# Storing the key pages before the value pages, with fewer filler products and two earlier gathers, in a paged attention kernel

### Which function is being tuned?

```python
w = weights[conditions]
x = x + einsum('bct,bcd->bdt', x, w)

q, k, v = project(x, Wq), project(x, Wk), project(x, Wv)
q, k = rope(rms(q), pos), rope(rms(k), pos)            # pos = kv_lens + t
blk, off = block_tables[b, pos // 16], pos % 16
k_blocks = k_blocks.at[blk, :, off, :].set(k)          # sequences may share pages: the last write stands
v_blocks = v_blocks.at[blk, :, off, :].set(v)
k_all, v_all = k_blocks[block_tables], v_blocks[block_tables]
scores = where(allowed(window=128), qg @ k_all * SCALE, -inf)
x = x + (softmax(scores) @ v_all) @ Wo
```

### What was edited?

ScalarE stores all three key parts, then all three value parts, where it alternated before. GpSimd issues the two gathers of `get_base(0)` before it waits for the fill, and all twelve first row writes stand together after it. GpSimd issues the rewritten-key gather of group 0 before the cached-value gather, which waits for a value part. Four counts of unused products go down: 6 to 5 and 3 to 2 ahead of the pipeline, 3, 3 to 2, 2 in its first two stages.

```diff
+            pool.wait_ge(lhs_tok_set, 1)
+            get_base(0)
             pool.wait_ge(row_set, 1)
             pool.wait_ge(rows_filled, 16)
-            put_rows(0, 4)
-            pool.wait_ge(lhs_tok_set, 1)
-            get_base(0)
-            put_rows(4, 12)
+            put_rows(0, 12)
...
             pool.wait_ge(upd_k_stored[ORDER[0]], 16)
             gather_cache(0, *keys[:3])
-            pool.wait_ge(upd_v_stored[ORDER[0]], 16)
-            gather_cache(0, *values[:3])
 
             for j in range(WR):
                 pool.wait_ge(upd_k_stored[j], 16)
             gather_new(0, KG, k_in, upd[0])
+            pool.wait_ge(upd_v_stored[ORDER[0]], 16)
+            gather_cache(0, *values[:3])
             for j in range(WR):
                 pool.wait_ge(upd_v_stored[j], 16)
             gather_new(0, VG, v_in, upd[1])
...
-                for i, (kv, j) in enumerate(LAYS):
-                    act.wait_ge(laid, i + 1)
+                for kv, j in ((kv, j) for kv in range(2) for j in ORDER):
+                    act.wait_ge(laid, LAYS.index((kv, j)) + 1)
                     act.dma_start(upd[kv][P * j:P * (j + 1), :], BASE[j][kv]).then_inc((upd_k_stored, upd_v_stored)[kv][j], 16)
...
-            stay_busy(6, 7)
+            stay_busy(5, 7)
             pe.wait_ge(k_in[0], 32)
-            stay_busy(3, 7)
+            stay_busy(2, 7)
             pe.wait_ge(kt_set, 1)
             stay_busy(1, 7)
...
-                    stay_busy((3, 3, 1, 1)[j], 7)
+                    stay_busy((2, 2, 1, 1)[j], 7)
```

### Where does the old version spend its time?

How to read it: one execution, slowest core, us unless ns; L and a number is a source line. 1 busy time by engine, 2 the same in 40 slices (tenths; PEclk the granted TensorE clock), 3 DMA queues, 4 the chain that set the end, 5 groups by cost and what they waited for, 6 DMA issues and landing times.

```text
span 400.4 us, 13122 instructions
## 1 busy us (share of the span) xinstructions
PE 347.8 (87%) x5068; PEld 261.1 (65%) x5068; DVE 344.7 (86%) x650; ACT 271.2 (68%) x870; POOL 216.2 (54%) x238
## 2 busy tenths in 40 slices
PE   0459998999630789999999999999999999999995
PEld 0248787787420235777777777777777777777774
DVE  5994987889999759999998998998999999999832
ACT  1257767664412105987888888888888888888781
POOL 5000587878902136775765775775775775674200
PEclk9999999999965689999999999999999999999999
DMA  5999974472799743234334334343334333332001
GB/s 186 218 412 314 299 242 150 164 255 87 273 381 421 278 143 119 79 93 144 98 112 145 97 101 133 105 121 121 95 103 137 103 111 123 106 117 88 15 28 41
DMA packets 28040, 63.63 MB, mean 159 GB/s; under 512 B 12876, under 2 KB 21996, under 8 KB 23185
## 3 DMA queue, kind: packets, MB, share of 16 engines
q0 software_dynamic: 11760, 33.16, 26.1%
q1 hardware_dynamic: 13280, 23.62, 17.5%
q10 hardware_dynamic: 2976, 6.55, 4.5%
HBM read 93.08 MB, written 21.50 MB: 286 GB/s over the span
## 4 chain that ended last, share of the span: by engine, by line
PE 53%; DMA 19%; issue 9%; POOL 8%; DVE 8%; SPq 1%; ACT 1%; POOLq 0%; DVEq 0%
PE bank L1137 15%; PE bank L1103 11%; PE bank L1147 8%; PE bank L1115 7%; PE bank L1124 7%; POOL new_rows L391 7%; DMA new_rows<-in_k_blocks 7%; DMA arena<-new_rows 5%; PE bank L1095 4%; DMA updated_k<-arena 3%; DVE arena L764 3%; DVE arena L756 2%; PE bank L1076 2%; DMA q_rows<-in_l_w,ints 2%; DMA arena<-updated_k,ints 1%
## 5 line engine op out<-in xcount | busy, mean ns | idle before, releaser
L756 DVE STREAM_TRANSPOSE arena<-arena 128x1024 f32<-128x1024 f32 x64 | 121.3, 1897 | 4.2 <-DMA arena<-updated_k,ints 4.2
L940 ACT ACTIVATE arena<-bank,arena 128x176 f32<-128x176 f32 x256 | 100.0, 407 | 18.3 <-DVE arena L764 17.9
L764 DVE TENSOR_REDUCE arena<-bank 128x2 f32<-128x352 f32 x128 | 59.9, 508 | 21.4 <-PE bank L1103 21.4
L1137 PEld LDWEIGHTS bank<-arena 88*64 88x64 f32 x2048 | 64.9, 138 | 14.6 <-issue 10.6
L1137 PE MATMUL bank<-arena 88*64 88x32 f32 x2048 | 72.0, 224 | 1.2 <-issue 0.2
L947 ACT ACTIVATE arena<-bank 88x512 f32<-88x512 f32 x128 | 69.0, 589 | 1.0 <-PE bank L1115 1.0
L436 POOL TENSOR_SCALAR arena<-consts,small 128x176 f32<-128x176 f32 x32 | 30.1, 941 | 59.7 <-PE bank L1103 59.6
L953 ACT ACTIVATE arena<-bank 88x512 f32<-88x512 f32 x64 | 38.1, 595 | 33.8 <-PE bank L1124 33.7
L391 POOL DMA_INDIRECT new_rows<-arena,ints x32 | 37.2, 1164 | 42.8 <-DMA new_rows<-in_k_blocks 33.3
L940 ACT ACTIVATION_READ_ACCUMULATOR arena<-bank,arena 128x1 f32 x256 | 53.0, 207 | 0.0
L1103 PE MATMUL bank<-arena 32*64 32x176 f32 x1024 | 52.8, 320 | 0.0
(11 more groups left out here) (147 smaller groups left out, 536.0 us busy)
## 6 DMA issues: line engine op xcount, KB each, us to landing
arena<-new_rows SPq DMA_DIRECT2D x3, 2048.0 KB, 12.3
x_res<-in_x SPq DMA_DIRECT2D x4, 1024.0 KB, 8.2
out<-arena SPq DMA_DIRECT2D x32, 128.0 KB, 1.7
updated_k<-arena ACTq DMA_DIRECT2D x3, 1024.0 KB, 9.3
updated_v<-arena ACTq DMA_DIRECT2D x3, 1024.0 KB, 9.5
consts<-in_consts SPq DMA_DIRECT2D x1, 885.5 KB, 5.3
l_rows<-q_rows SPq DMA_DIRECT2D x1, 512.0 KB, 3.1
new_rows<-arena,ints POOLq DMA_INDIRECT x32
```

Of the source, the lines that this page charges most:

```text
L756: dve.transpose(turned[p][:, cols].rearrange("p (g k o) -> p g o k", g=G // 2, o=BLOCK), buf[p][:, cols].rearrange("p (g o d) -> p g o d", ...
L764: ins = dve.tensor_reduce(NMAX[m][:, 2 * r:2 * r + 2], S_PS[2 * c_ + r][:, 0:2 * KEYS].rearrange("p (y k) -> p y k", k=KEYS), AX.X, ALU.min)
L940: ins = act.activation(PR[c_][:, u, :], S_PS[2 * c_ + r][:, KEYS * y:KEYS * (y + 1)], ACT.Exp, bias=NMAX[m][:, u:u + 1], scale=-1.0, accum ...
L1137: ins = pe.matmul(O_PS[c_][64 * x:64 * (x + 1), 64 * y + HD * r:64 * y + HD * (r + 1)], PT[m % 4][0:CH, at_:at_ + 64], VR[n2][0:CH, from_: ...
```

### What were the times without the change?

| what | value |
|---|---|
| median of three runs | 401.62 us |
| the profiled execution | 402.2 us, span 400.4 us |
| mean granted TensorE clock | 0.965 |
| TensorE busy | 347.8 us (87%) |
| VectorE busy | 344.7 us (86%) |
| ScalarE busy | 271.2 us (68%) |
| GpSimd busy | 216.2 us (54%) |
| chain that ended last | PE 53%, DMA 19%, issue 9%, POOL 8%, DVE 8% |
| VectorE idle before the page transpositions (line 756) | 4.2 us, all ended by the gather from `updated_k` |
| unused products (line 1076) | 36 matmul records, 20.7 us busy, 720 ns each |

### What was expected?

The prediction took two stretches of the chain that ended last as touched, with TensorE setting the pace from about 160 us. Stores won 2.8 us, row writes lost 0.2 us: 2.6 us won, 399.0 us, range 396.2 to 401.8.

### Faster or slower?

Slower: a run takes 2.6% more time than it did.

The changed kernel took 413.35 us (median of six runs, 409.43 to 420.76) against 401.28 us before. The ratio is 1.026, with a 95% interval of 1.021 to 1.031: about 10.4 us slower.

What follows compares the result with a forecast made beforehand.

Steps and rivals of the forecast that it cites:

- From about 160 us on TensorE sets an unchanged pace: Late part of the chain that ended last: TensorE's pace stays the same, so time won or lost earlier arrives at the end.
- With keys stored first, the last key store lands near 130 us and the keys are there by 137.5 us: Key stores and rewritten-key gather: last store lands near 130 us, keys arrive by 137.5 us, when VectorE finishes its query work.
- the 4 to 5 us that the prediction gave to the first scores: Start of the scores: with keys stored first, they come 4 to 5 us earlier, helped by the shorter filler.
- The value gather stays or slips by half a microsecond, and 2.8 us are won: Value gather at 140.0 us barely moves; second group's keys land near 153.7 us; 2.8 us won from the stores.
- The row writes lose 0.2 us: Row writes after the fill: at most 0.4 us gained, early gathers sharing DMA engines may delay the fill; 0.2 us lost.
- The way to a loss that was named: Strongest way to no gain: 2 MB of gathers delay the fill 6 us or more, costing about 2 us; 402.5 us.

### Why was the prediction wrong?

A gain of 2.6 us was forecast, and about 10.4 us were lost. The main cause is that the changed order of stores and gathers makes pages come later. That order alone, with no other part of the change, had the second group's rewritten keys asked for at 152.7 us instead of 147.9 and took 404.9 us against 401.3 us, 4.0 us lost by its ratio of 1.010, with TensorE's clock full. The two early gathers cost about 2.0 us more: with them, and still all the filler (the products whose results nobody uses), the kernel took 407.5 us. The last 4.3 us come with the smaller filler, which cost nothing in nine runs of ten where the pages came as before (402.0 us). Pages that come late and less filler together leave TensorE idle for 1.8 us just ahead of its first output products, and after that it ran at a granted clock of 0.50: for 41 us in the profiled execution, for about 17 us in those of two kernels with two more filler products in other places (411.1 and 411.6 us). With two filler products put into exactly that stretch, all else as changed, the long spell was gone, the clock of every run was 0.955 or more instead of 0.946 or less, and the kernel took 409.0 us instead of 413.4 us (ratios 1.020 and 1.026, whose intervals overlap).

**From about 160 us on TensorE sets an unchanged pace.** This step failed and cost 4.3 us. The pace holds only while the clock does. The profile showed a tile taking 7.5 us at full clock and 13.3 us at half. The Trainium skill, page "TensorE: Matmul & The Clock Gate", section "What's actually happening", knows two levels, 1.2 and 2.4 GHz; the trace agrees: granted clock 0.50 or 1.00, and 32 equal output products in 1.92 or 1.13 us. The prediction looked at what filler products cost in time and not at what they keep up. Cutting them alone changed nothing in nine runs of ten (402.0 us, ratio 1.002, 0.999 to 1.004); the tenth took 410.2 us at a clock of 0.935. Cutting them where gathers also came late cost 4.3 us, the difference between ratios of 1.026 and 1.015. Over ten kernels the idle stretch before the first output products and the clock of the ten microseconds after 170 us went together in the profiled executions, one of each kernel:

| kernel | idle stretch, us | clock, 170 to 180 us |
|---|---|---|
| before | none | 1.00 |
| changed, gather order back | none | 1.00 |
| changed, stretch filled | none | 0.83 |
| before with filler cut | 0.40 | 0.83 |
| changed, all filler back | 0.85 | 1.00 |
| before with the two orders changed | 1.23 | 1.00 |
| changed, two products more in the fourth stage | 1.28 | 0.50 |
| changed, stage filler back | 1.37 | 0.50 |
| changed | 1.83 | 0.50 |
| changed, filler ahead of the pipeline back | 2.46 | 0.50 |

The lengths in the middle lie too close together, and single runs of one kernel differ too much (407.5 to 422.6 us with the stage filler back), for a limit to be read from this.

**With keys stored first, the last key store lands near 130 us and the keys are there by 137.5 us.** The first half held: the last key store landed at 130.9 us instead of 135.4. The second did not: the keys were transposed from 143.85 us, 1.8 us later than before. The step that failed was to take the store for the only gate. A second stood right behind it, the gather of cached keys. In the kernel before it landed at 134.2 us, so that with this gather unmoved an earlier store could save 1.2 us at most, and not the 4 to 5 us that the prediction gave to the first scores. In the changed kernel it was issued at 126.6 us, 1.7 us later, took 10.9 us and released GpSimd last. What is not shown is how much of that length is the value stores. The Trainium skill, page "DMA: Bandwidth & Descriptors", section "Issuing engines are not separate DMA queues", says that DMAs started by ScalarE, SyncE and GpSimd run on the same 16 engines and interleave; the trace agrees as far as it goes: 10.9 us for this gather with the value stores right behind it, 9.3 us for the same gather before, when key and value stores alternated, and 5.3 us for the median gather from the cache.

**The value gather stays or slips by half a microsecond, and 2.8 us are won.** It slipped by 5.7 us (145.6 us after 140.0), since GpSimd issues in order: the cached values were asked for only after the rewritten keys' wait, and the second group's keys after the values. Instead of 2.8 us won, the two orders alone, with full filler and no early gathers, lost 4.0 us (404.9 us, ratio 1.010, 1.007 to 1.013), with the clock full and 2.8 us of TensorE's idle time before output products. The term was also above its own bound: the second group's keys were said to be able to move up by no more than 2.7 us.

**The row writes lose 0.2 us.** The direction held, the size was about 2.0 us (a ratio of 1.015 with and 1.010 without the early gathers, all filler and both orders alike), and the place was another. The prediction watched the fill, which was hardly delayed. What stood behind the fill in its queue was: TensorE waited 0.8 to 1.8 us for the third quarter of `x` in each of the seven kernels with early gathers, and never in the three without. The keys of the next chunk, and the row writes, came later by about as much.

The way to a loss that was named, a late fill with 402.5 us, was not the one that came, and its price did not follow from its own terms: 401.6 us and about 2 us give 403.6 us. The range had no room for a fall of the clock, nor for gathers that come later.

### What carries over to other kernels?

Before cutting products that nobody uses, look for the places where they alone keep TensorE from standing idle, time the cut in more than a few runs, and ask what else in the same change makes real work arrive later. When a wait is to be taken away, find the second wait behind it in the trace, and follow what the engine that issues in order will now ask for later. A transfer moved into a stretch where the DMA engines are busy can delay what stands last in another queue (here the third quarter of `x`, 32.0 us from issue instead of 27.3), so look there and not only at the transfer that the chain names.

### What did the runs show of the hardware?

A spell of half clock went on while TensorE was busy: in the changed kernel TensorE was 10.00 us busy of every 10.00 us from 170 us on, and the clock stayed at 0.50 until about 205 us; with the filler ahead of the pipeline put back, one profiled execution stayed at 0.50 from about 166 to 247 us, busy throughout, and took 439.6 us. The same kernel's other runs took 411.6 to 414.5 us at mean clocks of 0.939 to 0.947 instead of 0.872, so the length of the spell differs from run to run.
